# Softmax denominators of 13 of 16 heads summed in four column groups, inverted once, and spread over partitions through DRAM

**Profile.** How to read it: one execution, slowest core, us unless ns; L and a number is a source line. 1 busy time by engine, 2 the same in 40 slices (tenths; PEclk the granted TensorE clock), 3 DMA queues, 4 the chain that set the end, 5 groups by cost and what they waited for, 6 DMA issues and landing times.

```text
span 1828.3 us, 22539 instructions; the slowest of 8 cores (1825.9 to 1828.3 us)
## 1 busy us (share of the span) xinstructions
PE 1798.1 (98%) x8448; PEld 814.5 (45%) x8448; DVE 711.5 (39%) x841; ACT 536.4 (29%) x539; POOL 143.4 (8%) x252
## 2 busy tenths in 40 slices
PE   6999999999999999999999999999999999999997
PEld 2444444444444444434444444444444444444444
DVE  5436777777666666688620000000000030210315
ACT  0135556555555555672211111111110000000001
POOL 3001000000000011010000000000000000000011
PEclk9999999999999999999999999999999999999999
DMA  9934323223253324375876544545544485565776
GB/s 162 161 71 76 61 56 67 55 56 61 59 99 60 53 38 62 57 115 152 230 165 112 81 73 77 79 73 80 75 75 70 75 161 88 95 106 76 156 128 177
DMA packets 70889, 172.45 MB, mean 94 GB/s; under 512 B 22912, under 2 KB 22912, under 8 KB 68480
## 3 DMA queue, kind: packets, MB, share of 16 engines
q0 software_dynamic: 29952, 109.07, 39.4%
q1 hardware_dynamic: 39680, 59.85, 12.6%
q10 hardware_dynamic: 1152, 2.10, 0.5%
HBM read 248.58 MB, written 27.26 MB: 151 GB/s over the span
## 4 chain that ended last, share of the span: by engine, by line
PE 97%; DMA 1%; ACT 1%; DVE 0%; issue 0%; DVEq 0%; POOL 0%; ACTq 0%; POOLq 0%
PE ps L784 24%; PE ps L755 23%; PE ps L469 12%; PE ps L460 12%; PE ps L464 6%; PE ps L607 6%; PE ps L658 6%; PE ps L725 5%; PE ps L744 2%; PE ps L627 1%; PE ps L617 1%; DMA W<-wvc 1%; ACT X L874 0%; PE ps L800 0%; DVE X L1042 0%
## 5 line engine op out<-in xcount | busy, mean ns | idle before, releaser
L755 PE MATMUL ps<-X,W 128*128 128x512 bf16 x1920 | 414.6, 379 | 0.0
L784 PE MATMUL ps<-W,H 128*128 128x512 bf16 x1904 | 412.1, 379 | 0.0
L874 ACT ACTIVATE X<-ps,neg_b 128x1024 bf16<-128x1024 f32 x256 | 284.5, 1112 | 242.1 <-PE ps L658 232.6
L1042 DVE TENSOR_TENSOR X<-X 128x1024 f32<-128x1024 f32 x224 | 274.4, 1225 | 180.1 <-ACT X L874 169.9
L755 PEld LDWEIGHTS ps<-X,W 128*128 128x128 bf16 x1920 | 187.8, 98 | 226.6
L784 PEld LDWEIGHTS ps<-W,H 128*128 128x128 bf16 x1904 | 186.3, 98 | 224.6
L1121 DVE TENSOR_TENSOR X<-ps,bo_bc 128x512 f32<-128x512 f32 x24 | 16.6, 691 | 662.0 <-PE ps L784 660.3
L469 PE MATMUL ps<-W,H 128*128 128x512 bf16 x768 | 188.9, 382 | 15.3 <-DMA W<-wvc 15.3
L917 ACT ACTIVATE H<-ps,b_sb 128x1024 bf16<-128x1024 f32 x64 | 71.3, 1114 | 353.1 <-PE ps L755 347.6
L607 PE MATMUL ps<-X,H 128*128 128x512 bf16 x512 | 152.2, 379 | 2.0 <-ACT X L874 1.7
L658 PE MATMUL ps<-X 128*128 128x512 bf16 x480 | 142.7, 379 | 0.5 <-DVE nprod L986 0.4
(11 more groups left out here) (119 smaller groups left out, 1081.4 us busy)
## 6 DMA issues: line engine op xcount, KB each, us to landing
W<-p1t POOLq DMA_DIRECT2D x62, 512.0 KB, 5.9
W<-p2n POOLq DMA_DIRECT2D x60, 512.0 KB, 8.5
H<-xtc POOLq DMA_DIRECT2D x16, 512.0 KB, 50.7
W<-wqt POOLq DMA_DIRECT2D x16, 512.0 KB, 7.8
xpieces<-xn SPq DMA_DIRECT2D x32, 256.0 KB, 3.9
xbo_scr<-xpieces SPq DMA_DIRECT2D x32, 256.0 KB, 4.3
H<-xbo_scr SPq DMA_DIRECT2D x8, 1024.0 KB, 7.1
x_scr<-H SPq DMA_DIRECT2D x8, 1024.0 KB, 4.9
```

What stands on the lines that cost most here:

```text
L755: ins = t.matmul(bank[b0 + c], wslab[ring(ho)][:, half(i, 128)], X[:, i * 1024 + c * 512:i * 1024 + (c + 1) * 512], start=(i == 0), stop=( ...
L784: ins = t.matmul(bank[s], hid[k][:, half(s, 128)], w[:, half(i, 512)], start=(k == 0), stop=(k == (31 if p == 3 and s == 7 else 63)))
L874: a.activation(out=pbuf[n % 3], in_=pair[turn(h, tc) % 2], func=AF.Exp, bias=neg_b[:, h:h + 1]).then_inc(a_exp, 1)
L1042: v.tensor_add(acc, acc, pbuf[n % 3]).then_inc(d_acc, 1)
```

**Timings so far.**

- time, median of 3 runs: 1830.33 us (1829.89 to 1830.41)
- the profiled execution: 1830.17 us, of which the span of its slowest core is 1828.3 us
- TensorE busy, share of the span: 98%
- VectorE, ScalarE, GpSimd busy: 39%, 29%, 8%
- chain that ended last, by engine: PE 97%, DMA 1%, ACT 1%
- granted TensorE clock of the cores: 0.998 to 0.999

**Computes.**

```python
q = (x @ Wq.T + bq).reshape(b, s, h, dh) * cos(rot)
k = (x @ Wk.T + bk).reshape(b, s, h, dh) * sin(rot)
v = (x @ Wv.T + bv).reshape(b, s, h, dh)
scores = einsum('bshd,bthd->bhst', q, k) / sqrt(dh) * spiral_weight[None, :, None, None]
attn = softmax(scores, axis=-1)
x = layernorm(x + einsum('bhst,bthd->bshd', attn, v).reshape(b, s, d) @ Wo.T + bo)
x = layernorm(x + gelu(x @ proj1.T + proj1_bias) @ proj2.T + proj2_bias)
```

**Change tried.** For the first 13 heads `denom` writes four groups of 32 PSUM partitions in place of one of 128: group c sums the 256 queries of quarter c, so 8 matmuls of 128x32 weights and 256 columns take the place of 4 of 128x128 weights and 512 columns. The copy on ScalarE is then 128x256 in place of 128x1024, and one reciprocal of 128x256 in step 3 takes the place of four in steps 3 to 6. GpSimd's queue stores one partition of each group (4 rows of 1 KB) to DRAM, waits for that, and loads the 1,024 values back to all 128 partitions of `rec`. `normalise` waits for this load too, and stands in step 11 in place of step 7. Heads 13, 14 and 15 are as they were. The new tile `rec4` lies in the memory of the LayerNorm statistics.

```diff
+    rec_scr = nc.dram_tensor("rec_scr", [4, 256], F32, kind="Internal").ap()
...
-        ln_st = [sbuf(f"ln_st{i}", [128, 24 if i < 7 else 30], F32) for i in range(8)]
+        rec4 = sbuf("rec4", [128, 256], F32)
+        ln_st = [rec4[:, i * 24:i * 24 + (24 if i < 7 else 30)] for i in range(8)]
...
             for h in range(16):
+                if 2 <= h < 15:
+                    e.wait_ge(d_rec, h - 1)
+                    e.dma_start(out=rec_scr[:], in_=rec4[0:128:32, :]).then_inc(s_rst, 16)
+                    e.wait_ge(s_rst, 16 * (h - 1))
+                    e.dma_start(out=rec, in_=rec_scr.rearrange("a b -> (a b)").unsqueeze(0)
+                                .to_broadcast([128, 1024])).then_inc(s_rec, 16)
                 if h < 15:
                     if h < 14:
                         e.wait_ge(pe_k, 4 * (h + 1))
...
             def denom(h, dst):
                 t.wait_ge(d_hl, h + 1)
+                if h < 13:
+                    for part in range(2):
+                        for c in range(4):
+                            ins = t.matmul(dst[32 * c:32 * c + 32, 0:256], ones_sq_sb[:, 0:32],
+                                           hl[:, half(4 * part + c, 256)],
+                                           start=(part == 0), stop=(part == 1))
+                    ins.then_inc(pe_den, 1)
+                    return
                 for sc in range(2):
...
             def denom_out(h, src):
                 a.wait_ge(pe_den, h + 1)
-                a.activation(out=rec if h < 15 else rec15, in_=src, func=AF.Copy).then_inc(a_den, 1)
+                if h < 13:
+                    a.activation(out=rec4[:], in_=src[:, 0:256], func=AF.Copy).then_inc(a_den, 1)
+                else:
+                    a.activation(out=rec if h < 15 else rec15, in_=src,
+                                 func=AF.Copy).then_inc(a_den, 1)
...
             def normalise(h):
                 v.wait_ge(a_av, h + 1)
+                if h < 13:
+                    v.wait_ge(s_rec, 16 * (h + 1))
                 v.drain()
...
-                    if 0 < h < 15 and 3 <= tc <= 6:
-                        recip(h - 1, tc - 3)
-                    if 0 < h < 15 and tc == 7:
+                    if 0 < h < 14 and tc == 3:
+                        v.wait_ge(a_den, h)
+                        v.reciprocal(rec4[:], rec4[:]).then_inc(d_rec, 1)
+                    if h == 14 and 3 <= tc <= 6:
+                        recip(13, tc - 3)
+                    if 0 < h < 15 and tc == (11 if h < 14 else 7):
                         normalise(h - 1)
```

More of the change, by code:

```diff
@@ L213, in build @@
         s_b2 = sem("s_b2")
+        s_rst, s_rec = sem("s_rst"), sem("s_rec")
         s_xt = [sem(f"s_xt{i}") for i in range(8)]
@@ L250, in build @@
         d_acc, d_hl, d_norm = sem("d_acc"), sem("d_hl"), sem("d_norm")
+        d_rec = sem("d_rec")
         d_xbo, d_r1 = sem("d_xbo"), sem("d_r1")
@@ L1127, in _ @@
                         v.drain()
-                        v.bn_aggr(ln_mv[s][:], ln_st[s][:]).then_inc(d_mv2, 1)
+                        v.bn_aggr(ln_mv[s][:], ln_st[s]).then_inc(d_mv2, 1)
                         v.wait_ge(a_sd2, s + 1)
```

**Forecast.** TensorE was taken to bound the stage of the heads: 1830.3 us less 5.6 for the sums, plus 2.5 given back through VectorE, less 0.7 of waits for ScalarE, gave 1826.5 us, between 1823.0 and 1829.5.

**After the run.** Change in run time: -0.2%.

| | before | after |
|---|---|---|
| time, median | 1830.10 us | 1826.32 us |
| ratio after to before, 95% interval | | 0.998 (0.9972 to 0.9987) |
| span of the slowest core in the profiled execution | 1828.3 us | 1824.9 us |
| busy: PE, DVE, ACT, POOL | 1798.1, 711.5, 536.4, 143.4 us | 1794.7, 646.0, 528.1, 162.1 us |

The kernel is 3.8 us (0.2%) faster. VectorE lost 65 us of work and GpSimd gained 19 us, almost all of it time in which TensorE was busy anyway.

A forecast was written before the change was run, and what follows sets the result against it.

The forecast's parts named there:

- sum: Whole kernel: 1830.3 - 5.6 + 2.5 - 0.7 = 1826.5 us.
- The saving per head: TensorE's matmuls of the softmax sums: 0.31 to 0.64 us saved, likeliest 0.43 us, times 13.
- The cost: Multiplication moved to VectorE's step 11, ahead of the bound's work, delays TensorE in heads 8 to 12: 2.5 us, up to 4.
- The 0.7 us of waits behind ScalarE: Score matmuls wait 1.7 us in all for ScalarE's exponential; 0.7 us of it goes, since ScalarE's copy gets shorter.
- the stall: In heads 8 to 12, step 11: 1.3 us inserted delays `nprod` by 0.9 us, TensorE by about 0.5 us.
- The transfers cost no time: The two transfers have some 20 us between steps 3 and 11, so no wait for them was expected.

**Why the prediction was right in its sum and wrong in two terms.**

**The main cause.** The kernel became faster because TensorE, which bounds the stage of the heads, spends 0.44 us in place of 0.86 us on the softmax sums of a head: eight matmuls of 256 columns in four column groups for four of 512 columns over the full width. That is 0.425 us in each of 13 heads, 5.5 us. With this change of the matmuls alone (bringing the sums to all partitions left out) the kernel took 1824.9 us against 1830.39 us before, and the heads were 5.51 us shorter in the trace. Of this, 1.7 us was given back where the multiplication by the reciprocals had moved: 0.235 us in heads 1, 2, 5, 6, 7 and 0.51 us in head 4. With the multiplication in step 9 in place of 11 the kernel took 1825.22 us, 5.2 us under the kernel before, and no head from 1 to 13 lost anything; with only the multiplication moved to step 11, the old kernel's heads grew by 1.71 us. 5.5 less 1.7 is 3.8 us, and the measured gain is 3.8 us; a further 0.23 us that head 15 loses in the trace (below) makes it 3.6 us, a difference smaller than the spread of the runs.

**The saving per head was sized rightly.** The prediction took it from sums that stood in column groups already, those for the bound of the next head's exponent: 0.11 us for each four matmuls of 256 columns, twice, plus 0.2 us for getting in and out, 0.43 us in all; measured 0.44 us. The Trainium skill ("TensorEngine Tiling (Array Packing)", Key Properties) says that different tiles can run their matmuls in parallel and that a change of the tiling mode drains the engine. On the first the trace agrees: 0.11 us for four matmuls of 256 columns is half of the 0.22 us that one full-width matmul of 512 columns takes in the chain, so four take the time of one. By that rate eight would take 0.22 us, so the other half of the 0.44 us goes on entry and exit; that this is a drain, no run here shows.

**The cost was foreseen at the right place on VectorE, in the wrong heads and by the wrong wait.** The heads differ in their "jobs", projections for later heads that fill TensorE's time. The prediction expected 2.5 us from the five heads with ten jobs, where VectorE also takes a block of V out of PSUM in step 11, and nothing from those with nine. It was the other way round. The step that failed was the reading of which matmul needs what: the matmul at 571.20 in head 9 was taken for the scores that wait for the bound's result, `nprod`, but it is the multiplication with V. The scores come at 572.71, as the chain before shows:

```profile
571.20 0.43 PE ps L607 x2
571.63 1.08 PE ps L469 x5
572.71 0.43 PE ps L658 x2
```

So `nprod`, ending at 570.79, had 1.9 us to spare, not 0.4. The wait that does end late is an earlier one: `norm_all`, the matmul that brings the bound's maxima to all partitions, waits for `nsel`, which VectorE makes of them. Before the change `nsel` was ready 0.95 us ahead of its weight load in five of the heads with nine jobs, 0.81 us in head 4, and 1.17 us in those with ten.

In the nine-job heads ScalarE copies Q out of PSUM and squares it ahead of step 11's exponential. VectorE's addition waits for that exponential, so the multiplication behind it starts only after the sums of the bound have ended, 0.68 us after they began (0.95 in head 4), and `nsel` comes 1.18 us later (1.32 in head 4): more than there was to spare. In the ten-job heads the multiplication starts 0.28 us before those sums, and `nsel` comes 0.82 us later, near the 0.9 us that the prediction gave for the delay; with 1.17 us to spare it costs nothing. With the Q square put behind that exponential in the nine-job heads, the multiplication still in step 11, the kernel took 1825.30 us and none of the heads 1 to 13 lost anything. In head 4 the Q square starts 0.28 us later still, for a reason the profile does not show, and the loss is 0.28 us larger.

**The 0.7 us of waits behind ScalarE did not go.** The matmuls with V (called scores in the prediction) wait for the exponential for 1.7 us in all, before and after. The shorter copy falls where TensorE has other work: the matmul change alone, with the old copy, saved the same 0.42 to 0.43 us in each head.

**The sum came out right by luck.** 0.8 us too much was charged for the stall (2.5 for 1.7), and 0.7 us was credited for waits that stayed; the two errors cancel.

**The transfers cost no time in heads 1 to 13, as forecast.** The store of 4 rows landed in 1.7 to 5.0 us and the load of 512 KB to all partitions in 4.0 to 6.2 us on core 5. In head 6 the load was issued at 355.84, and even the slowest of these would have landed by 363, 11 us before the multiplication began at 374.67. With the multiplication in step 9 VectorE did not wait for it either. Over all heads and cores the load landed at least 8.8 us ahead of the multiplication, and 3.3 us with the multiplication in step 9.

**What stays open.** Late in head 15 the changed kernel loses 0.23 us, and so do its variants with the multiplication in step 9 and with the Q square moved; the old kernel with the column groups alone, or with the multiplication moved alone, does not. In the three that lose, on all eight cores, VectorE's addition of step 4 starts about 0.4 us late (in the changed kernel, core 5, 0.46 us behind the addition before it, against 0.09 us in the kernel before), and the additions behind it follow one another without a gap that could make up for it. The profile puts this idle time down to "issue"; what causes it, and whether the transfers have a part in it, is not shown.

**What to carry to other kernels.**

Where one engine bounds a stage, count the change in its own instructions and nothing else first: 0.425 us times 13 on TensorE was the gain, and 65 us less on VectorE was worth nothing. Then, before moving an operation on another engine to a place with "plenty of time", find the first result behind it that the bounding engine waits for, identify that instruction by its operands (which tile it reads), and read its slack in each kind of iteration, since the order on a third engine may make the slack differ. Here a load of weights that started 0.12 us after its operand was ready was such a wait, even where the profile calls the idle time "issue".

**What was not expected of the hardware.**

The late `nsel` shows up in the profile's idle times hardly at all: TensorE's matmuls seem to wait for VectorE for 1.1 us in three cases after and 0.8 us in two before, and the rest of the loss appears as idle time of the weight load that ended by "issue". These are the idle times of `norm_all` before and after, both on core 5:

```profile
  issue: 1.7, 2
  DVE nsel L976: 0.8, 2
```

```profile
  issue: 4.8, 8
  DVE nsel L1002: 1.1, 3
```

The six further cases under "issue" are the six heads that lost time. In five of them the late operand cost 0.235 us, with the overlap of the weight load and the matmuls ahead of it lost and no idle time of the matmul shown; in head 4 the matmul itself also sat idle for 0.3 us.
